# First LayerNorm of a two-layer adaLN block: rows from tile 7 on transposed by DMA, scaled and shifted in block-wide ScalarE instructions

### What does this kernel compute?

```python
# mod = silu(c) @ wmod, split into sa, ca, ga, sb, cb, gb (one row of 1024 for each sequence)
h = _layernorm(x, axis=-1) * (1 + ca) + sa
x = x + ga * _L0_attn_ref(h, pos, Wq, Wk, Wv, Wpost, Wrel, per_dim_scale)
h = _layernorm(x, axis=-1) * (1 + cb) + sb
x = x + gb * _L0_ffn_ref(h, W_r, W_k, W_v, mu_r, mu_k)
return x

# attention: q, k, v = h @ W.T, 8 heads of 128, chunks of 12 queries, each with 24 keys (12 past);
#   logits = tanh((q k + rel_shift(q rel_k)) / 50) * 50; softmax; @ v; @ Wpost.T
# ffn: x_prev = x shifted by one row; r = sigmoid((mu_r x + (1-mu_r) x_prev) @ W_r.T)
#   k = (mu_k x + (1-mu_k) x_prev) @ W_k.T; out = r * (relu(k)^2 @ W_v.T)
```

### What was edited?

Tiles 7 to 16 of the first LayerNorm are no longer transposed on TensorE. The sync queue issues a DMA transpose from `xn` straight into `hb`, 12 in all, as a tile that straddles two blocks needs two. `hb` then holds the rows without scale and shift; ScalarE applies these in place, one instruction for each block and 128 columns of the contraction (24 in all), at the slots of `SH_AT`. Blocks 2 to 4 get some padding (`HPAD`), the 12 rows that block 3 shares with block 2 are copied after the latter is scaled, and four tiles move by one or two slots.

```diff
+FIRST_T = 7
+HPAD = (0, 0, 12, 4, 12)
+def t_dests(n):
+    out = []
+    for b in range(2, 5):
+        lo = max(128 * n, BLK[b][0] if b == 3 else BLK[b][0] - 12 - HPAD[b])
+        hi = min(128 * n + ROWS[n], -(-sum(BLK[b]) // 16) * 16)
+        if lo < hi:
+            out.append((b, HPAD[b] + 12 + lo - BLK[b][0], lo - 128 * n, hi - lo))
+    return out
+T_DONE = {n: 16 * sum(len(t_dests(i)) for i in range(n, FIRST_T - 1, -2)) for n in range(FIRST_T, NTILE)}
...
-LN_AT = {6: 7, 10: 8, 16: 9, 30: 10, 31: 11, 36: 12, 61: 13, 65: 14, 70: 15, 79: 16, 89: 17, 94: 18, 101: 19}
+LN_AT = {6: 7, 10: 8, 15: 9, 29: 10, 31: 11, 36: 12, 61: 13, 65: 14, 70: 15, 77: 16, 89: 17, 94: 18, 101: 19}
...
+SH_AT = {2: 17, 3: 48, 4: 79}
...
@@ tensor
             if ot == 0 and b:
-                t.wait_ge(a_he, LN_HI[b] - 4)
+                t.wait_ge(*((a_he, 3) if b == 1 else (a_hs, 8 * b - 8)))
+                if b == 3:
+                    t.wait_ge(a_ho, 1)
...
-            if s in LN_AT:
+            if s in LN_AT and LN_AT[s] >= NTILE:
                 transposes(LN_AT[s])
...
@@ vector, norm: when xn[n % 2] may be written again
+            elif n in T_DONE and n - 2 >= FIRST_T:
+                v.wait_ge(s_t1[n % 2], T_DONE[n - 2])
...
             elif n >= 2:
                 v.wait_ge(p_tr, n - 1)
...
@@ scalar
-            if n < NTILE and ln_dests(n)[-1][0] >= 3:
-                a.wait_ge(p_v, 8 * ln_dests(n)[-1][0] - 16)
...
+        def shift(b, ct):
+            lo = CW * ct + (max(0, 128 * FIRST_T - BLK[b][0]) + 12 if b < 4 else 0) + HPAD[b]
+            hi = CW * ct + HPAD[b] + 12 + BLK[b][1]
+            if ct == 0:
+                for n in range(FIRST_T, LN_HI[b]):
+                    a.wait_ge(s_t1[n % 2], T_DONE[n])
+            if b == 3 and ct == 0:
+                a.wait_ge(a_hs, 8)
+                a.wait_ge(p_v, 8)
+                a.copy(out=h3(hb[0], HPAD[3], 12),
+                       in_=h3(hb[2], HPAD[2] + 12 + BLK[3][0] - 12 - BLK[2][0], 12)).then_inc(a_ho, 1)
+            a.activation(out=hb[b % 3][:, lo:hi], in_=hb[b % 3][:, lo:hi], func=AF.Identity,
+                         scale=col["ca"][:, ct:ct + 1], bias=col["sa"][:, ct:ct + 1]).then_inc(a_hs, 1)
...
-            if s - HEV in LN_AT:
+            if s - HEV in LN_AT and LN_AT[s - HEV] >= NTILE:
                 evict(LN_AT[s - HEV])
+            for b in (2, 3, 4):
+                if 0 <= s - SH_AT[b] < 4:
+                    shift(b, 2 * (s - SH_AT[b]))
+                    shift(b, 2 * (s - SH_AT[b]) + 1)
...
@@ sync
+        def transpose_h(n):
+            q.wait_ge(d_xn, n + 1)
+            for b, at, lo, m in t_dests(n):
+                if b >= 3:
+                    q.wait_ge(p_v, 8 * b - 16)
+                q.dma_start_transpose(out=h3(hb[b % 3], at, m), in_=xn[n % 2][lo:lo + m, 0:1024]).then_inc(s_t1[n % 2], 16)
...
+            if s in LN_AT and LN_AT[s] < NTILE:
+                transpose_h(LN_AT[s])
             if s in LN_AT and LN_AT[s] + 3 < NTILE:
                 load_x(LN_AT[s] + 3)
```

More of the change, by code:

```diff
@@ L186, in build_program @@
     a_re, a_ka, a_th = sem("act_relu"), sem("act_ka"), sem("act_tanh_r")
+    s_t1 = [sem(f"h_transposed{i}") for i in range(2)]
+    a_hs, a_ho = sem("act_hshift"), sem("act_halo")
     a_h0, a_h1 = sem("act_h0"), sem("act_h0_tail")
@@ L229, in ln_dests, with tr_no @@
             if lo < hi:
-                out.append((b, 12 + lo - BLK[b][0], lo - 128 * n, hi - lo))
+                out.append((b, HPAD[b] + 12 + lo - BLK[b][0], lo - 128 * n, hi - lo))
         return out
+    def tr_no(n):
+        return n if n < FIRST_T else n - NTILE + FIRST_T
     def pt_of(n):
@@ L291, in transposes @@
             if n >= 4:
-                t.wait_ge(*((a_he, n - 4) if n > 4 else (a_q, 7)))
+                t.wait_ge(*((a_he, tr_no(n) - 4) if n > 4 else (a_q, 7)))
             if attended[0]:
@@ L300, in transposes @@
             m.then_inc(p_tr, 1)
-            transposed[0] = n + 1
+            transposed[0] = tr_no(n) + 1
         def gate(i, name):
@@ L319, in qk_unit @@
             if kind == "q":
-                ps, w, lo, n, done = pd(("q", b, ot), a_q, 8 * b + ot + 1), wt[0], 12, bn, p_q
+                ps, w, lo, n, done = pd(("q", b, ot), a_q, 8 * b + ot + 1), wt[0], 12 + HPAD[b], bn, p_q
             else:
-                ps, w, lo, n, done = pd(("k", b, ot), d_k, 8 * b + ot + 1), wt[1], 0, bn + 12, p_k
+                ps, w, lo, n, done = pd(("k", b, ot), d_k, 8 * b + ot + 1), wt[1], HPAD[b], bn + 12, p_k
             for ct in range(8):
@@ L333, in v_unit @@
             for ct in range(8):
-                mm = t.matmul(out=ps[0:m, 0:512], lhsT=hb[b % 3][:, CW * ct + g0:CW * ct + g0 + m],
+                mm = t.matmul(out=ps[0:m, 0:512], lhsT=hb[b % 3][:, CW * ct + HPAD[b] + g0:CW * ct + HPAD[b] + g0 + m],
                              rhs=wt[2][:, 1024 * ct + 512 * hf:1024 * ct + 512 * hf + 512],
@@ L564, in norm @@
             elif n >= FIRST_X:
-                v.wait_ge(p_tr, NTILE + 2 + n - FIRST_X)
+                v.wait_ge(p_tr, FIRST_T + 2 + n - FIRST_X)
+            elif n in T_DONE and n - 2 >= FIRST_T:
+                v.wait_ge(s_t1[n % 2], T_DONE[n - 2])
+            elif n in (NTILE, NTILE + 1):
+                v.wait_ge(s_t1[n % 2], T_DONE[n - 2])
+            elif n == NTILE + 2:
+                v.wait_ge(p_tr, FIRST_T + 1)
             elif n >= 2:
@@ L579, in tail_mask @@
         def tail_mask():
-            w = 12 + T - 8 - BLK[4][0]
-            v.wait_ge(a_he, NTILE - 4)
+            w = HPAD[4] + 12 + T - 8 - BLK[4][0]
+            v.wait_ge(a_hs, 24)
             v.wait_ge(s_ld["tm"], 16)
@@ L704, in mix_diff @@
                 v.wait_ge(p_v, 24)
-                v.wait_ge(a_he, NTILE - 1)
+                v.wait_ge(a_he, 6)
             else:
@@ L806, in vector @@
                 norm(LN_AT[s + NRX])
-            if s - HEV - 1 in LN_AT and LN_AT[s - HEV - 1] == NTILE - 1:
+            if s == SH_AT[4] + 4:
                 tail_mask()
@@ L885, in evict @@
             sc, sh = (col["ca"], col["sa"]) if n < NTILE else (col["cb"], col["sb"])
-            a.wait_ge(p_tr, n + 1)
+            a.wait_ge(p_tr, tr_no(n) + 1)
             if n == NTILE:
```

### Where does the old version spend its time?

How to read it: one execution, slowest core, us unless ns; L and a number is a source line. 1 busy time by engine, 2 the same in 40 slices (tenths; PEclk the granted TensorE clock), 3 DMA queues, 4 the chain that set the end, 5 groups by cost and what they waited for, 6 DMA issues and landing times.

```text
span 627.7 us, 9909 instructions; the slowest of 8 cores (611.1 to 627.7 us)
## 1 busy us (share of the span) xinstructions
PE 511.5 (81%) x3032; PEld 279.6 (45%) x3032; DVE 375.5 (60%) x654; ACT 275.4 (44%) x534; POOL 58.4 (9%) x88
## 2 busy tenths in 40 slices
PE   0254668788767979989789999989787999999997
PEld 0111334445534635545446555554333454545452
DVE  0865501159934657459676675966269788777253
ACT  2043667354516754324324664443403636363521
POOL 2200100102120111002200211000010101010000
PEclk9997778799887969989789998989997999999999
DMA  7789973898476579687795359775844443302021
GB/s 192 252 251 334 341 249 109 271 270 298 162 225 194 176 198 302 228 215 267 206 274 190 110 145 261 249 280 152 173 130 152 137 153 101 138 20 102 0 102 39
DMA packets 64403, 119.98 MB, mean 191 GB/s; under 512 B 35936, under 2 KB 36384, under 8 KB 64352
## 3 DMA queue, kind: packets, MB, share of 16 engines
q1 hardware_dynamic: 62304, 114.14, 58.0%
q0 software_dynamic: 2048, 5.21, 2.8%
HBM read 89.62 MB, written 22.04 MB: 178 GB/s over the span
## 4 chain that ended last, share of the span: by engine, by line
PE 41%; DMA 28%; DVE 13%; issue 8%; ACT 5%; SPq 3%; DVEq 1%; POOL 0%; ACTq 0%; POOLq 0%
DMA a2d<-ao 8%; PE PD L422 7%; PE PAV L422 6%; PE PD L402 6%; DMA x2d<-xc 5%; DMA av<-a2d 5%; PE PD L324 4%; PE PSC L422 4%; PE PD L413 3%; ACT h L895 3%; PE PAV L413 2%; PE PD L334 2%; DMA wt<-wq 2%; DMA wt<-wcol 2%; DMA ex<-posf 2%
## 5 line engine op out<-in xcount | busy, mean ns | idle before, releaser
L324 PE MATMUL PD<-h,wt 128*128 128x420 bf16 (+2 forms) x520 | 102.7, 352 | 6.5 <-DVE k L652 3.1
L402 PE MATMUL PD<-wt,av 128*128 128x512 bf16 (+1 forms) x264 | 73.5, 435 | 20.1 <-DMA av<-a2d 20.1
L334 PE MATMUL PD<-wt,h 128*120 128x512 bf16 (+1 forms) x320 | 74.1, 387 | 0.0
L324 PEld LDWEIGHTS PD<-h,wt 128*128 128x128 bf16 x520 | 51.1, 101 | 48.7 <-issue 13.5
L1047 POOL TENSOR_TENSOR mv<-mv,c_nh 128x1 f32<-128x1 f32 (+1 forms) x34 | 31.4, 923 | 358.3 <-DVE mv L553 346.8
L906 ACT CAST vt<-PD 120x512 bf16<-120x512 f32 (+1 forms) x40 | 23.5, 591 | 71.1 <-PE PD L334 58.7
L334 PEld LDWEIGHTS PD<-wt,h 128*120 128x120 bf16 (+1 forms) x320 | 41.6, 134 | 25.8 <-issue 1.9
L402 PEld LDWEIGHTS PD<-wt,av 128*128 128x128 bf16 (+1 forms) x264 | 27.8, 110 | 56.7 <-issue 36.9
L691 DVE TENSOR_TENSOR xc<-PD,xc 128x512 f32<-128x512 f32 (+1 forms) x33 | 22.6, 689 | 46.2 <-PE PD L402 45.6
L895 ACT ACTIVATE h<-PAV,col_sa,col_ca 128x128 bf16<-128x128 bf16 (+7 forms) x128 | 43.0, 455 | 14.1 <-PE PAV L299 13.9
L871 ACT CAST wt<-st 128x1024 bf16<-128x1024 f32 x32 | 32.9, 1050 | 18.4 <-DMA st<-wq 14.6
(11 more groups left out here) (148 smaller groups left out, 865.2 us busy)
## 6 DMA issues: line engine op xcount, KB each, us to landing
st<-wcol SPq DMA_DIRECT2D x24, 512.0 KB, 8.4
xc<-x_in SPq DMA_DIRECT2D x17, 512.0 KB, 5.3
x2d<-xc SPq DMA_DIRECT2D x16, 512.0 KB, 5.2
out<-st SPq DMA_DIRECT2D x16, 512.0 KB, 2.6
xt<-x_in SPq DMA_DIRECT2D x15, 512.0 KB, 10.3
st<-wk SPq DMA_DIRECT2D x12, 512.0 KB, 7.3
st<-wv SPq DMA_DIRECT2D x12, 512.0 KB, 6.2
st<-wmod SPq DMA_DIRECT2D x12, 512.0 KB, 5.5
```

Source lines behind the costliest of these rows:

```text
L324: m = t.matmul(out=ps[:, 0:n], lhsT=w[:, 1024 * ct + 128 * ot:1024 * ct + 128 * ot + 128], rhs=hb[b % 3][:, CW * ct + lo:CW * ct + lo + n] ...
L334: mm = t.matmul(out=ps[0:m, 0:512], lhsT=hb[b % 3][:, CW * ct + g0:CW * ct + g0 + m], rhs=wt[2][:, 1024 * ct + 512 * hf:1024 * ct + 512 * ...
L402: m = t.matmul(out=ps[0:r, 0:512], lhsT=avt[tl % 3][:, 128 * h:128 * h + r], rhs=wt[3][:, 1024 * h + 512 * hf:1024 * h + 512 * hf + 512], ...
```

### How long did it take before?

| | before |
|---|---|
| time, median of 3 runs | 623.38 us (621.24 to 671.66) |
| profiled execution, own time | 629.35 us |
| profiled execution, span of the slowest core (core 2) | 627.7 us |
| spans of the 8 cores | 611.1 to 627.7 us |
| mean granted TensorE clock of the cores | 0.929 to 0.958 |
| busy: PE, DVE, ACT, POOL | 511.5, 375.5, 275.4, 58.4 us |
| DMA | 119.98 MB, mean 191 GB/s |

### Did it help?

The changed kernel is slower, by 2.0%; whether by more than 2% the interval leaves open. Times in us; the ratio is of the changed kernel's time to that of the kernel before, with its 95% interval. One of the four runs before (671.66 us) was in a slower state and is left out of the ratio.

The account below looks back on a forecast made before the run. TensorE was taken to set the pace in the 140 slots between about 120 and 440 us; 14.5 us of removed work and waits, less 3 and 4 us of av waits, gave 7.5 us, so about 616 us, range 603 to 631.

Parts of the forecast that it names:

- strongest way to a slower kernel: Slots 17 and 79: late transposes stall in-order ScalarE, then TensorE, 7 us twice; about 638 us; slower by over 2%: 0.16.
- The removed work: Slots between about 120 and 440 us: ten tiles' TensorE transposes, 8.5 us, plus 6 us of h waits; bound 14.5 us.
- took off 4 us for it: Where TensorE waits for av, shorter slots only lengthen that wait, store and load taking 5.6 us each; costs 4 us.
- The DMA transposes: Twelve in the sync queue, 32 us of queue time spread over 300 us; about 3 us of longer av waits.
- The 2.7 us to landing: Landing time assumed for each new DMA transpose from xn; 12 x 2.7 = 32 us of a queue's time.
- The 24 block-wide instructions should fit into ScalarE's holes: Scale and shift at slots 17, 48 and 79 should fit ScalarE's holes; no term in the sum.
- Two readings of the kernel before: Between about 120 and 440 us: TensorE busy eight to nine tenths of each slice, DMA engines six to nine.

### Why was the prediction wrong?

The prediction said 616 us, with 638 us as the strongest way to a slower kernel; the changed kernel took 635.3 us against 622.3, ratio 1.020. The main cause of the outcome is that ScalarE's scale and shift came to stand, as one batch for a whole block, between the last transpose and the block's first matmul. With the ten tiles transposed by DMA, but without these instructions, the copy of the shared rows, the tail mask and the moved slots, the kernel took 1.0042 of the time before; the whole change took 1.020, 9.8 us more. Most of it arose at one place: in the six slots around block 4's start the changed kernel lost 7.4 us against the kernel before, and the one with the transposes alone lost nothing. The moved slots alone, put into the kernel before, measured 1.0016 [0.9975, 1.0057], 1.0 us, and lost nothing at that place.

**The removed work: 8.5 us of transposes and 6 us of waits, an upper bound of 14.5 us.** This is the term that was mis-sized first. With TensorE's transposes and ScalarE's evictions of tiles 7 to 16 taken out and nothing in their place the kernel gained 0.5%, 3.1 us [0.7, 5.5]. The work was there, and so were the waits for the evictions; but TensorE's waits for the av loads rose from 14.1 to 23.0 us in the mean of the cores. A group's output goes to DRAM by a store and comes back by a load, on a queue that they share with copies of half a megabyte; `post`, the projection that reads it, comes a fixed number of slots later. Slots that TensorE leaves sooner did not make that way shorter. The prediction saw this and took off 4 us for it; 11.4 us of its bound did not come, and 8.9 us of longer waits for av are most of them.

**The DMA transposes: 3 us of longer waits in the queue.** Right in sign, too small, and of another kind. They cost 5.7 us (1.0042 against 0.9950, intervals apart), and not by longer waits for av, which were 23.0 us without them and 23.5 us with them. The 2.7 us to landing came from the feed-forward part, from 438 us on, where the DMA engines are less busy (core 2 before: 0.37 between 470 and 560 us, 0.71 between 125 and 470); in the slots they landed in 6.0 to 7.0 us (medians of the cores), and one issue held SyncE for 1.1 us at the least and up to 8.5 us, where a plain copy's took 0.3 us at the least. The two normalised buffers are held that long: at the old slots VectorE stood 5.2 us in the mean for one of them, and TensorE 3.1 us behind it, but by slot 53 shorter waits for av had made that up. How the 5.7 us split between issue, traffic and the granted clock (0.943 and 0.942 of the dies with the transposes, 0.951 and 0.949 without) was not separated. With every transpose of the changed kernel cut to 16 rows, which leaves the issue, it took 630.8 us instead of 635.3.

**"The 24 block-wide instructions should fit into ScalarE's holes."** This step failed: the prediction put it at nothing, and it is most of the loss. Without it the change would have been slower too, but by 0.4% only. ScalarE is busy 44% of the span, but a share of holes says nothing about where they must lie. Before, a tile's eviction ran while earlier tiles' matmuls did, and at block 4's start eight instructions on 16 rows (2.19 us) were left. Now nothing of a block can be scaled until its last transpose has landed, and nothing of the next block's q starts until all eight instructions of some 0.7 us, and for block 4 VectorE's tail mask behind them, are done. TensorE stood 4.1 to 6.6 us there, 5.1 us in the mean of the cores, and 0 before. Behind that wait its granted clock was down at 0.50: the first eight matmuls of q took 2.2 to 2.9 us instead of 1.5, so that the place cost about 2 us more than the wait. With the instructions cut to 16 columns TensorE still stood 3.0 us, but the clock fell on two cores only, the loss in these six slots went from 7.4 to 2.3 us, and the kernel took 1.0126; so the instructions' length is about 4.6 us of the 9.8, the clock included. The rest is not divided: eight shorter instructions, the mask, the copy, the moved slots and the wait for the last transpose remain in it.

**The strongest way to a slower kernel: late transposes hold ScalarE at slots 17 and 79, and TensorE stands 7 us twice.** The time came near, in part by luck. At slot 79, block 4's start, the place and nearly the size were right, the actor not: ScalarE waited for that transpose on four of eight cores, and 2.4 us at most, the rest were its own instructions. At slot 17, block 2's start, TensorE waited 0.9 us in the mean for ScalarE. That the danger is real showed when most of block 4 was scaled six slots earlier: ScalarE then waited 12 to 15 us for a transpose that SyncE had not yet issued (on one core it was held by an older wait, for a store to land), and the kernel took 1.026 of the time before, no better than the change itself.

Two readings of the kernel before were too high as well: between 120 and 440 us TensorE's slices show six to nine tenths, not eight to nine, and those of the DMA engines three to nine, not six to nine.

In the sum: 3.1 us gained, 5.7 and 9.8 us lost, 12.4 us slower, which is the measured ratio. The parts come from differences of single kernels, so they add up by construction; that each would cost the same without the others is not shown.

The Trainium skill, DMA: Bandwidth & Descriptors, section Rules for kernel authors, advises to issue a DMA early and to wait on its semaphore late. The runs agree and add a condition: with the wait six slots earlier ScalarE stood 12 to 15 us instead of 2.4 at most, though its slot 73 was three slots after the issue's in the schedule; on one core it came 4.5 us before the issue in time.

### What carries over to other kernels?

Before work is moved off the busiest engine, look at what it will wait for next: if a round trip through DRAM stands a fixed number of steps behind, the freed time can come back as that wait, as 8.9 us did here, and it is cheap to measure with the work simply left out. Do not merge small per-tile steps into one batch that needs the last tile and is needed by the next matmul, even when the batch has fewer busy microseconds; count with the wait what TensorE's lower clock costs behind it. Scaling the part that the last tile does not touch earlier is open: the one try here, six slots earlier, met a transpose that had not landed and gained nothing. Take a DMA's time to landing from the stretch where it will run, and count how long it holds its source buffer: slots on two engines with the same number are not the same time.

### What did the runs show of the hardware?

- A DMA transpose from SBUF held SyncE at least 1.12 us for its issue (median 1.4 to 2.2 us by core, longest 8.5 us), where a copy's issue took 0.3 us at the least; cut to 16 rows the least was still 1.08 us, the longest 2.1 us. It landed in 6.0 to 7.0 us in the slots (medians of the cores), in 5.6 to 6.4 us with 16 rows.
- After 6.6 us in which TensorE stood, its granted clock was 0.50 (1.2 GHz) for the next 4.5 us, and eight 128x408 matmuls took 2.88 us; at 1.00 (2.4 GHz), without such a wait, they took 1.54 us (core 3). The slower matmuls came on all eight cores, after waits of 4.1 to 6.6 us.
- ScalarE's in-place scale and shift took 390 ns for 16 columns, 667 ns for 352 and 714 ns for 408; eight in a row took 2.45 us and, with 408 columns, 5.05 us. Some 25 times the columns is twice the time.
- Ahead of the first av load of core 3 the second attention store was issued 171.21 us from the start, right behind a transpose, an x load and a weight load, and the av load that waits for it came 8.8 us later; before, the store was issued at 167.06 and the load 6.8 us later. SyncE's issues, changed kernel first, then before:

```profile
168.77 1.22 SPq L1171 DMA_TRANSPOSE h<-xn  x1
170.08 0.52 SPq L1151 DMA_DIRECT2D xt<-x_in  x1
170.69 0.43 SPq L1186 DMA_DIRECT2D st<-wr  x1
171.21 0.43 SPq L1206 DMA_DIRECT2D a2d<-ao  x1
180.02 1.22 SPq L1215 DMA_TRANSPOSE av<-a2d  x1
```

```profile
164.11 0.38 SPq L1106 DMA_DIRECT2D xt<-x_in  x1
166.64 0.33 SPq L1134 DMA_DIRECT2D st<-wr  x1
167.06 0.41 SPq L1154 DMA_DIRECT2D a2d<-ao  x1
173.90 1.33 SPq L1163 DMA_TRANSPOSE av<-a2d  x1
```
